# Reordering the opening of a two-layer transformer kernel: router ahead of V, low halves moved between VectorE and GpSimd

### What does this kernel compute?

```python
xn = layernorm(x)                              # layer 0
q, k, v = xn @ Wq, xn @ Wk, xn @ Wv            # 16 query heads, 8 key/value heads of 128
log_g = log_sigmoid(6.906768 + xn @ Wg)        # one gate per token and key/value head
a = tril((q @ k.T / sqrt(128)) ** 2 * exp(cumsum(log_g)[t] - cumsum(log_g)[s]))
y = (a @ v) / (a.sum(-1) + 1e-6)
s = y @ Wc + bc
w = route(sigmoid(xn @ Wr.T + br))             # best 4 of 8 groups, then best 6 of 32 experts
g = shared(xn) + sum_e w[:, e] * square(relu(xn @ W1[e].T)) @ W2[e].T
x = x + s * silu(g)
# layer 1: layernorm, gated cumulative mixer, softmax router over 16 experts (4 of them), silu experts
```

### Which lines change?

- TensorE: the router's products come ahead of V's first tile; V's first tile takes its high and its token-low products first and the weights' low halves last. The sums of the gates come after the third projection, ahead of V's fourth tile. The runs of matmuls on constants ahead of V, of the sums, of the first fill are dropped, `WARM_TURN` stays.
- ScalarE: for each half of the tokens a plain copy, the high half, and the high half of one piece of weights, in that order. It copies V's first part to SBUF too, as it did the second part.
- VectorE: makes the low halves of the first two pieces of weights, between the tokens' low halves. It makes no low half of V any more.
- GpSimd: makes all low halves of V from ScalarE's copies. V's first part comes after the first head's mask. It no longer makes the low halves of the first two pieces.
- The series for log(1+u) is summed in two lanes side by side, in powers of the fourth order, 14 operations where there were 19.
- DMA: two small constants come ahead of the third piece of weights; three pieces of weights are issued ahead of the store of the gates' sums. The first gates' load waits until V's low halves are made, since V's copies lie in the same place.

```diff
@@ -69,7 +69,8 @@
 H_SLOTS = 3
 MIX_G, MIX_V, MIX_U = range(3)
 CONSTS = 7
-WARM_UP, WARM_TOKENS, WARM_VALUES, WARM_SUMS, WARM_SCORES, WARM_TURN, WARM_NORM = 13, 3, 2, 3, 6, 2, 14
+LOG_TERMS = 3
+WARM_UP, WARM_TOKENS, WARM_TURN, WARM_NORM = 13, 3, 2, 14
 AHEAD_W = 3
 
 COL_AT = {"bu": 0, "bv": 2, "bg1": 4, "bg2": 5, "conv0": 7, "conv1": 9, "conv2": 11, "conv_b": 13, "bc": 15}
@@ -147,7 +148,7 @@
 
 def lo_on_vector(p):
 
-    return p >= PIECE["e1", 0] and p % 2 == 1
+    return p < KC or (p >= PIECE["e1", 0] and p % 2 == 1)
 
 
 def lo_count(p):
@@ -275,6 +276,9 @@
         z, absz, den, ratio, poly, logg = dec
         u, q2 = (scratch[:, AT_INV + n * small:AT_INV + (n + 1) * small] for n in (6, 7))
         g = area(AT_INV + 8 * small, P)
+        q4, lanes = poly, area(AT_INV + 8 * small + P, 2, small)
+        terms = scratch[:, AT_INV + 10 * small + P:AT_INV + (10 + 2 * LOG_TERMS) * small + P].rearrange(
+            "p (n l s) -> p n l s", n=LOG_TERMS, l=2)
 
 
         x_tok, norm_tok = area(LN_XC, TT, D), area(LN_SQ, TT, D)
@@ -286,7 +290,8 @@
             return ring_ps[:, 2 + n, 0:TT // 2]
         xc, sq, rstd, newt = area(LN_XC, KC, T), area(LN_SQ, KC, T), area(LN_RSTD, T), area(LN_NEWT, T)
 
-        e_gate0, v_copy = area(AT_GATE, 4, T), area(AT_V, TT, T)
+        e_gate0 = area(AT_GATE, 4, T)
+        v_copy = [area(AT_GATE, TT, T), area(AT_V, TT, T)]
         e_act, e_h, e_gate1 = area(0, E_SLOTS, T), area(E_SLOTS * T, E_SLOTS, T), area(MIX_SUM, 4, T)
         silu = area(0, KC, T)
 
@@ -342,7 +347,7 @@
             "rt_logit rt_score_ready rt_gates rt_turned rt_copied rt_stored0 rt_stored1 rt_steps rt_scaled rt_ln rt_root")
         v_proj, v_hi_ready, v_ready, v_copied, v_ready1 = sems("v_proj v_hi_ready v_ready v_copied v_ready1")
         g_loaded = sem("g_loaded")
-        low_added, low_summed = sems("low_added low_summed")
+        low_added, low_summed, log_terms = sems("low_added low_summed log_terms")
         (decay_raw, decay_ready, qk_proj, qk_hi_ready, qk_ready, scored, decayed, squared, a_ready,
          summed, weighed, logged, inv_raw, fixed, y_hi_ready, y_ready, out_ready, out_added) = sems(
             "decay_raw decay_ready qk_proj qk_hi_ready qk_ready scored decayed squared a_ready "
@@ -453,19 +458,19 @@
             sp.dma_start(rw0[:, :, :], a["rw0"]).then_inc(rw0_loaded, 16)
             load_w(0)
             load_w(1)
-            load_w(2)
             sp.dma_start(cols[:, :], a["cols"]).then_inc(cols_loaded, 16)
             sp.dma_start(br0[:, :], a["br0"].to_broadcast([P, E0])).then_inc(cols_loaded, 16)
+            load_w(2)
             sp.dma_start(rw1[:, :, :], a["rw1"]).then_inc(rw1_loaded, 16)
             load_w(3)
             load_w(4)
             load_w(5)
             load_wc(0)
+            for p in range(len(OPENING) + 1, len(OPENING) + 1 + RAW_SLOTS):
+                load_w(p)
             sp.wait_ge(g_t_ready, 1)
             sp.dma_start(g_rows.rearrange("h (j t) -> (h j) t", t=P), g_t[0:small, :]).then_inc(g_stored, 16)
             sp.wait_ge(g_stored, 16)
-            for p in range(len(OPENING) + 1, len(OPENING) + 1 + RAW_SLOTS):
-                load_w(p)
             for h in range(HKV):
                 f, step = fills(h), h * (SLOTS + 1)
                 if h + 1 < HKV:
@@ -476,6 +481,7 @@
                 load_ahead(step + 1)
                 if h == 0:
                     store_gates(ex0, E0, 1)
+                    sp.wait_ge(v_ready, TT)
                     load_gates(ex0, 0)
                 load_next_gates(ex0, f[2])
                 load_ahead(step + 2)
@@ -558,16 +564,14 @@
 
             def first_values(bank, tok):
 
-                pe.wait_ge(xn_hi_ready, 1)
-                pe.wait_ge(w_hi_ready, KC)
+                pe.wait_ge(xn_ready, 1)
                 for k in range(KC):
+                    pe.wait_ge(w_hi_ready, k + 1)
                     pe.matmul(bank, xn_hi[:, k, tok], w(w_hi, "v", k, 0, VHALF), start=(k == 0), stop=False)
+                    pe.matmul(bank, xn_lo[:, k, tok], w(w_hi, "v", k, 0, VHALF), start=False, stop=False)
                 for k in range(KC):
                     wait_w(pe, "v", k)
-                    pe.matmul(bank, xn_hi[:, k, tok], w(w_lo, "v", k, 0, VHALF), start=False, stop=False)
-                pe.wait_ge(xn_ready, 1)
-                for k in range(KC):
-                    mm = pe.matmul(bank, xn_lo[:, k, tok], w(w_hi, "v", k, 0, VHALF), start=False, stop=(k == KC - 1))
+                    mm = pe.matmul(bank, xn_hi[:, k, tok], w(w_lo, "v", k, 0, VHALF), start=False, stop=(k == KC - 1))
                 return mm
 
             def values(part, tiles):
@@ -577,7 +581,7 @@
                     bank = v_bank(part, t)
                     if part == 1:
                         pe.wait_ge(log_out, 1)
-                    after(pe, v_copied if part else v_ready, t - 1)
+                    after(pe, v_copied, part * TT + t - 1 if part or t > 1 else 0)
                     tok = slice(t * P, (t + 1) * P)
                     if n == 0:
                         mm = first_values(bank, tok)
@@ -614,7 +618,7 @@
                 if n == 0:
                     pe.wait_ge(qk_ready, 3 * h + 2)
                     if h == 0:
-                        pe.wait_ge(v_ready, TT)
+                        pe.wait_ge(v_copied, TT)
                 if n == 2:
                     pe.wait_ge(qk_ready, 3 * h + 3)
                 after(pe, a_ready, h * NSCORE + n - 1)
@@ -654,6 +658,7 @@
                 i = h * REP + q
                 if i == 0:
                     pe.wait_ge(g_t_ready, 1)
+                    pe.wait_ge(v_ready, TT)
                 if q == 0 and h == HKV // 2:
                     pe.wait_ge(v_ready1, TT)
                 after(pe, y_ready, i)
@@ -705,7 +710,7 @@
 
             def out_first(e):
                 if e == 0:
-                    pe.wait_ge(v_copied, TT)
+                    pe.wait_ge(v_copied, 2 * TT)
                 pe.wait_ge(ex0.h_split, e + 1)
                 for chunk in range(KC):
                     at = KC * P + chunk * P
@@ -807,27 +812,23 @@
             pe.wait_ge(const_ready, CONSTS)
             keep_warm(WARM_UP)
             turn_tokens()
-            keep_warm(WARM_VALUES)
+            router(0, rw0, LOG0, range(TT))
             values(0, [0])
-            router(0, rw0, LOG0, range(TT))
             values(0, [1])
             project(0, 0)
             project(0, 1)
             values(0, [2])
             project(0, 2)
+            decay_sums()
             values(0, [3])
-            pe.wait_ge(log_out, 1)
-            keep_warm(WARM_SUMS)
-            decay_sums()
+            turn_g()
             values(1, [0])
-            turn_g()
             for h in range(HKV):
                 f, last = fills(h), h == HKV - 1
                 scores(h, 0)
                 scores(h, 1)
                 if h == 0:
                     values(1, [1])
-                    keep_warm_norm(WARM_SCORES)
                 fill(f[0])
                 scores(h, 2)
                 scores(h, 3)
@@ -890,10 +891,9 @@
             def tokens_high():
                 for n in range(HALVES):
                     act.wait_ge(tok_turned, (n + 1) * TT // 2)
+                    act.activation(xn[:, :, half(n)], turned(n), ACT.Copy).then_inc(normed, 1)
                     act.activation(xn_hi[:, :, half(n)], turned(n), ACT.Copy).then_inc(xn_hi_ready, 1)
-                for n in range(HALVES):
-                    act.wait_ge(xn_ready, n + 1)
-                    act.activation(xn[:, :, half(n)], turned(n), ACT.Copy).then_inc(normed, 1)
+                    split_hi(n)
 
             def layernorm():
                 for n in range(HALVES):
@@ -915,8 +915,7 @@
                 for t in tiles:
                     act.wait_ge(v_proj, part * TT + t + 1)
                     act.activation(v_hi[:, t, part * VHALF:(part + 1) * VHALF], v_bank(part, t), ACT.Copy).then_inc(v_hi_ready, 1)
-                    if part:
-                        act.activation(v_copy[:, t], v_bank(part, t), ACT.Copy).then_inc(v_copied, 1)
+                    act.activation(v_copy[part][:, t], v_bank(part, t), ACT.Copy).then_inc(v_copied, 1)
 
             def decays(h):
                 row = g_row if h else norm_ps
@@ -1011,14 +1010,12 @@
             act.preload_act_table_set("natural_log_exp_and_others")
             act.wait_ge(const_ready, CONSTS)
             deviations()
-            split_hi(0)
-            split_hi(1)
             tokens_high()
             split_hi(2)
+            act.wait_ge(absz_ready, 1)
+            act.activation(u[:, :], absz[:, :], ACT.Exp, scale=-1.0).then_inc(u_ready, 1)
             v_high(0, [0])
             split_hi(3)
-            act.wait_ge(absz_ready, 1)
-            act.activation(u[:, :], absz[:, :], ACT.Exp, scale=-1.0).then_inc(u_ready, 1)
             v_high(0, [1])
             act.wait_ge(rt_logit, 1)
```

(56 more changed lines are left out.)

### What did one profiled run look like?

How to read it: one execution, slowest core, us unless ns; L and a number is a source line. 1 busy time by engine, 2 the same in 40 slices (tenths; PEclk the granted TensorE clock), 3 DMA queues, 4 the chain that set the end, 5 groups by cost and what they waited for, 6 DMA issues and landing times.

```text
span 386.3 us, 5219 instructions; the slowest of 8 cores (379.9 to 386.3 us)
## 1 busy us (share of the span) xinstructions
PE 364.7 (94%) x1725; PEld 300.0 (78%) x1725; DVE 255.2 (66%) x468; ACT 210.6 (55%) x386; POOL 207.5 (54%) x261
## 2 busy tenths in 40 slices
PE   7899898999899999999999999998999899999994
PEld 6787686787688787787787787786697688888882
DVE  4398776785676776785785785775568966454434
ACT  4448555664674665664664664652668545445432
POOL 2663449757549538639539539446013365545631
PEclk9699899999999999999999999999999999999999
DMA  5403415607804802703703704403002273655201
GB/s 158 110 1 126 104 40 149 165 0 197 249 5 92 249 1 76 237 2 91 224 0 107 207 1 114 160 1 125 0 2 81 55 262 136 193 176 154 77 2 54
DMA packets 17499, 40.39 MB, mean 105 GB/s; under 512 B 2528, under 2 KB 3264, under 8 KB 17472
## 3 DMA queue, kind: packets, MB, share of 16 engines
q1 hardware_dynamic: 17472, 40.05, 34.9%
HBM read 39.40 MB, written 0.64 MB: 104 GB/s over the span
## 4 chain that ended last, share of the span: by engine, by line
PE 51%; DVE 22%; ACT 15%; issue 4%; DMA 4%; POOL 2%; SPq 1%; DVEq 0%; POOLq 0%
PE ring_ps L133 11%; PE ring_ps L135 10%; PE ring_ps L134 10%; PE acc_ps L133 5%; PE acc_ps L135 4%; PE acc_ps L134 4%; ACT scratch L930 3%; DVE ring_ps L1303 2%; DVE one_ps L1314 2%; DMA scratch<-gates 2%; ACT scratch L947 2%; ACT scratch L951 2%; DVE h_lo L1354 2%; ACT ring_ps L965 2%; ACT y_hi L957 2%
## 5 line engine op out<-in xcount | busy, mean ns | idle before, releaser
L1557 POOL TENSOR_TENSOR w_lo<-w_raw,w_hi 128x512 fp32r<-128x512 f32 (+2 forms) x65 | 87.9, 1357 | 36.9 <-ACT w_hi L879 33.4
L133 PE MATMUL ring_ps<-xn_hi,w_hi 128*128 128x512 f32 (+1 forms) x208 | 82.1, 395 | 5.1 <-DVE h_lo L1354 4.8
L134 PE MATMUL ring_ps<-xn_lo,w_hi 128*128 128x512 f32 (+1 forms) x208 | 80.3, 386 | 0.0
L135 PE MATMUL ring_ps<-xn_hi,w_lo 128*128 128x512 f32 (+1 forms) x208 | 80.3, 386 | 0.0
L133 PEld LDWEIGHTS ring_ps<-xn_hi,w_hi 128*128 128x128 f32 x208 | 39.3, 189 | 15.3 <-DVE h_lo L1354 8.1
L940 ACT ACTIVATE a_hi<-ring_ps 128x512 fp32r<-128x512 f32 (+2 forms) x48 | 25.2, 525 | 44.4 <-DVE ring_ps L1303 44.3
L135 PEld LDWEIGHTS ring_ps<-xn_hi,w_lo 128*128 128x128 f32 x208 | 39.1, 188 | 8.3
L134 PEld LDWEIGHTS ring_ps<-xn_lo,w_hi 128*128 128x128 f32 x208 | 39.3, 189 | 6.5
L1640 POOL TENSOR_TENSOR scratch<-scratch 128x512 f32<-128x512 f32 x16 | 21.2, 1325 | 29.6 <-ACT scratch L971 29.6
L1303 DVE TENSOR_TENSOR ring_ps<-ring_ps,scratch 128x512 f32<-128x512 f32 (+2 forms) x48 | 27.5, 603 | 12.7 <-PE ring_ps L135 12.7
L1545 POOL CAST w_hi<-w_raw 128x512 fp32r<-128x512 f32 (+1 forms) x43 | 27.9, 650 | 10.6 <-DMA w_raw<-in_w_e 6.0
(11 more groups left out here) (253 smaller groups left out, 860.3 us busy)
## 6 DMA issues: line engine op xcount, KB each, us to landing
scratch<-gates SPq DMA_DIRECT2D x24, 512.0 KB, 4.8
w_raw<-in_w_e SPq DMA_DIRECT2D x34, 256.0 KB, 3.9
w_raw<-in_w_e SPq DMA_DIRECT2D x20, 384.0 KB, 3.1
w_raw<-in_w_qk SPq DMA_DIRECT2D x8, 384.0 KB, 4.4
wc_raw<-in_w_c SPq DMA_DIRECT2D x8, 256.0 KB, 3.8
scratch<-g_rows SPq DMA_DIRECT2D x7, 256.0 KB, 5.0
w_raw<-in_w_v SPq DMA_DIRECT2D x4, 256.0 KB, 4.1
w_raw<-in_w_mix SPq DMA_DIRECT2D x3, 256.0 KB, 3.9
```

The lines of the kernel that those rows point to most:

```text
L133: pe.matmul(out, w_hi, x_hi, start=first, stop=False)
L134: pe.matmul(out, w_hi, x_lo, start=False, stop=False)
L135: return pe.matmul(out, w_lo, x_hi, start=False, stop=last)
L1557: ins = pool.tensor_tensor(w_lo[:, p % W_SLOTS, there], w_raw[:, p % RAW_SLOTS, there], w_hi[:, p % W_SLOTS, there].bitcast(F32), ALU.subt ...
```

### How fast was the old version?

| | us |
|---|---|
| time, median of 3 runs | 387.36 (385.31 to 388.37) |
| profiled execution, its own time | 388.01 |
| span of its slowest core | 386.3 |
| PE busy | 364.7 (94%) |
| DVE busy | 255.2 (66%) |
| ACT busy | 210.6 (55%) |
| POOL busy | 207.5 (54%) |

### What did the forecast say?

TensorE was taken to bound most of the span (94% busy), but not the opening; VectorE carries the chain from 20 to 43 us. 387.4 - 5 = 382.4, with 0.3 us left for dropped warming matmuls: 382.7 us, range 378.5 to 387.

### What happened to the run time?

Change in run time: +0.66%.

| | us |
|---|---|
| before, median of 10 runs | 386.70 |
| after, median of 10 runs | 389.64 |
| ratio after to before | 1.0066, 95% interval 1.0046 to 1.0087 |
| profiled execution after, its own time | 389.44 |
| span of its slowest core | 387.7 |

The kernel became slower by 0.66%, where 382.7 us was forecast.

The account below looks back on a forecast made before the run.

Parts of the forecast that it names:

- The opening's gain: Opening: router ends near 11 us, first value tile near 12.6, where both now end at 16.4; 3.5 to 4 us.
- VectorE's relief: VectorE's chain, 20 to 43 us: loses four subtractions of 0.69 us, 2.8 us, half counted because of ScalarE's copies.
- The sums of the gates: After the opening: gate sums, at 28.54 us, should come about 5 us earlier.
- GpSimd's four subtractions of V: GpSimd takes 5.3 us of work into a wait of up to 10.2 us for decays; V ready well before use.
- The dropped matmuls: Warming matmuls on constants, dropped by the change: 0.3 us left for them in the forecast time.
- The strongest way to the other side: GpSimd's work slows VectorE, TensorE falls to half clock after more waits; ends at 389 us; slower by over 1% 0.09.
- The log series: Series ending at 24.70 us gets some 1.5 us shorter and stays off the chain.

### Why was the prediction wrong?

It forecast a gain of about 5 us: 3.5 to 4 from a router and a first tile of V that end earlier, about 1.4 from subtractions taken off VectorE, and little cost on GpSimd and for the dropped matmuls on constants. Measured was a loss of 2.9 us (386.7 to 389.6, ratio 1.0066).

**The main cause.** After the opening TensorE waits twice for VectorE, 2.4 us ahead of the first head's third projection and 4.1 us ahead of its third group of scores, and behind them its granted clock is at 0.50, the 1.2 GHz level, for some microseconds (behind the first on six of the eight cores, behind the second on all). With both waits shortened (the low half of Q and K put back ahead of the router's group operations, and GpSimd's four subtractions for V held back by some 4 us) the kernel took 385.56 us instead of 389.64, 0.48% under the kernel before, and the clock stayed at 1.00 up to 35 us on all cores. The first edit alone gave 387.02 us (ratio 0.9985), the second alone 387.93 (1.0018). The Trainium skill, "TensorE: Matmul & The Clock Gate", section "What's actually happening", describes a level of 1.2 GHz for an engine that has been idle and one of 2.4 GHz for a busy one. The trace agrees wherever the clock fell, with 1.00 ahead of the gap and 0.50 behind it; on two cores it stayed at 1.00 behind the first wait.

**The opening's gain was sized on the wrong core.** The 3.5 to 4 us come from a router of 3.47 us at half speed, read from the page of the slowest core. That core alone was at half clock from 12 to 20 us, the other seven at 1.00. On core 0 the router took 1.87 us, and the logits were copied at 13.97 us before and 12.13 after: 1.84 us. The first tile of V, now behind the router, ended at 13.0 us instead of 12.2. The kernel before with only the opening's edits (router ahead of V, ScalarE's new order, the first two low halves on VectorE) took 385.71 us instead of 388.04 (ratio 0.9951), though its path was not shorter by the second weighing of V (48.4 to 49.5 us on cores at full clock, 48.4 to 49.0 before). By the traces it gains by sparing the slowest core its spell at half clock; no edit tests that by itself.

**VectorE's relief was not there.** Of the 2.8 us of subtractions taken off VectorE the prediction counted half, and set ScalarE's four added copies of V, 0.6 us each, against the other half. But of the 1.84 us only 0.38 are left when VectorE begins the router's scores, because it waited 1.85 us for ScalarE:

```profile
17.29 0.23 DVE L1205 TENSOR_SCALAR rt_score<-rt_score 128x128 f32<-128x128 f32 x1 [1.85 <-ACT rt_score L1021]
```

With V's first part left on VectorE and the added copies gone, that wait was 0.28 us. ScalarE was late for a second reason, which the prediction didn't have: the exponential for the gates now stands ahead of V's first high half. ScalarE waited 2.22 us for its input and made that high half at 14.50 us, where it made it at 12.74 before. Then the group operations, 1.6 us, stand ahead of the low half of Q and K where they stood behind it, and the lead is a delay of 1.15 us. The prediction said nothing of this swap in the diff, and it makes the first wait: with that one line put back the wait was 0.8 us. The sums of the gates, forecast some 5 us earlier, came 0.16 us later on core 0.

**GpSimd was not free.** The prediction put GpSimd's four subtractions of V into a time in which GpSimd waits up to 10.2 us, and so at no cost; it counted only GpSimd's own time. VectorE had routing operations on small tiles in that time, and three of them grew from 0.17, 0.29 and 0.23 us to 0.80, 1.10 and 1.17, 2.4 us in a row ahead of the low halves for which TensorE waited. With the subtractions held back they were 0.17, 0.29 and 0.23 again. Taking V's first part away from GpSimd altogether didn't help (389.57 us, wait 4.3 us), because by the trace it split weights at that time instead, from loads that the change issues earlier. The Trainium skill, "GPSIMD Engine Reference", section "Specifications", says that GpSimd shares its SBUF interfaces with VectorE and contends with VectorE's instructions that have two SBUF inputs or run in a two-port mode. The traces agree for the product of two SBUF tiles (1.10 us) and for the subtractions from PSUM, which stay as they were (1.14 and 1.15 us for two); the operations of a tile with a scalar (0.80 and 1.17 us) have one tile as input, and the profile doesn't show their mode.

**The dropped matmuls were underrated.** The prediction left 0.3 us for them. With matmuls on constants in the two waits four cores kept a clock of 1.00, and their second weighing began at 50.3 to 50.9 us instead of 53.2 to 54.7, about 3 us; what the whole kernel would gain by it was not measured. They matter only because the waits grew: with both waits shortened and none of the dropped matmuls put back the clock stayed at 1.00 up to 35 us.

**What held.** The strongest way to the other side was named with both of its parts, GpSimd beside VectorE and half clock after waits, and with 389 us as its time (measured 389.64). No sum stood behind the 389, so its closeness is in part luck. This way got the smaller chance: GpSimd's idle time was taken for room, although the prediction quotes a VectorE operation of 1.94 us beside GpSimd, and VectorE's small operations at 30 to 35 us were not looked at. The log series took 5.8 us instead of 7.4 on core 0 and stayed off the chain, as forecast. After 55 us nothing changed, so what the opening gave or took went to the end as forecast (3.2 us at the second weighing of V and 3.1 at the end, as a mean of the eight cores).

### What carries over to other kernels?

Read the length of a stage from a core that is typical, and the time from the slowest: here a spell at half clock on one core of eight made the page, and a router of 1.87 us was read as 3.47. When work moves to an idle GpSimd, list what VectorE does in that same stretch; small operations that read only SBUF took about four to six times as long there, and if TensorE waits for what follows them, it pays again in clock. When instructions of one engine change places, find for each what waits for it: putting one line back gave 2.6 us here (0.8% by the ratios).

### What did the runs show of the hardware?

- Beside GpSimd's subtractions some VectorE operations last until a GpSimd instruction ends. In the changed kernel's opening (core 6) an operation of a 128x32 tile with a constant took 1.64 us. It began at 12.73 and ended at 14.37, just after GpSimd's subtraction (14.34):

```profile
12.48 1.86 POOL L1545 TENSOR_TENSOR w_lo<-w_raw,w_hi 128x768 fp32r<-128x768 f32 x1 [9.70 <-ACT w_hi L880]
...
12.73 1.64 DVE L1168 TENSOR_SCALAR scratch<-logits 128x32 f32<-128x32 f32 x1
```

  The later three fit the same reading: GpSimd's four subtractions of V on that core took 5.21 us from 31.24, so by estimate they end near 32.5, 33.8, 35.1 and 36.5 us, and VectorE's operations of 0.81, 1.10 and 1.17 us end at 33.99, 35.33 and 36.54. Operations that read a tile in PSUM, and a reciprocal of a 128x4 tile (0.18 us), kept their length in the same stretch.

- TensorE's clock fell behind a wait of 2.4 us on six of eight cores and behind one of 4.1 us on all eight. With waits of 0.8 and 1.7 us in the same two places it stayed at 1.00 up to 35 us on all eight, and with the two long waits filled with matmuls on constants it stayed at 1.00 up to 60 us on the four cores read.
